# One-hot codes and weight products of a product-key expert layer in two wide vector operations instead of four

## The edit

The codes and weights are laid side by side for each pair of tokens: `codeT` holds for a pair of tokens the high code four times and the low code once, `weightT` the high and the low half of the weight. One comparison of 80x2560 against a joint iota makes four blocks of 32 for the high one-hot and one for the low one, and one product of 80x1024 makes both weighted copies. The copy of the high codes out of PSUM becomes a broadcast copy of 80x1024. The product now waits for the comparison right before it. Semaphore `hot_f_ready` is renamed to `hot_made`.

```diff
--- before.py
+++ after.py
@@ -48,6 +48,7 @@
 SUB = 16
 SUBS = GT // SUB
 SIDE = 2
+PARTS = NP // LOW + 1
 ROWS = GTILES * QH
 HITS = 2 * TOPK
 LOOKUPS = ROWS * TOPK // HITS
@@ -137,8 +138,7 @@
         first.close()
 
 
-        iota_p = sb("iota_p", [CODES, NP, SIDE], F16)
-        iota_f = sb("iota_f", [CODES, LOW, SIDE], F16)
+        iota_e = sb("iota_e", [CODES, PARTS, LOW, SIDE], F16)
         iota_c = sb("iota_c", [P, CAND, HITS], F16)
         chunks = sb("chunks", [P, 5, GT])
         act_h, gated = chunks[:, 0:2, :], chunks[:, 2:5, :]
@@ -162,16 +162,16 @@
             "p (n r k) -> p n r k", n=3, k=TOPK)
         top_w = sb("top_w", [P, ROWS, TOPK])
         w_sum = sb("w_sum", [P, 2, ROWS])
-        selT = sb("selT", [CODES, 4, GT], F16)
-        hot_p = sb("hot_p", [P, 2, SUB // SIDE, NP, SIDE], F16)
-        hot_f = sb("hot_f", [CODES, 2, SUB // SIDE, LOW, SIDE], F16)
-        hot_w = sb("hot_w", [P, 2, 2, SUB // SIDE, LOW, SIDE], F16)
-
-        hit_code = hot_p[:, :, :, :, :].rearrange("p a v n t -> p (a v n t)")[:, 0:4 * CAND * HITS].bitcast(F32).rearrange(
+        codeT = sb("codeT", [CODES, GT // SIDE, PARTS, SIDE], F16)
+        weightT = sb("weightT", [CODES, GT // SIDE, 2, SIDE], F16)
+        hot = sb("hot", [P, 2, SUB // SIDE, PARTS, LOW, SIDE], F16)
+        hot_w = sb("hot_w", [P, 2, SUB // SIDE, 2, LOW, SIDE], F16)
+
+        hit_code = hot[:, :, :, :, :, :].rearrange("p a v m n t -> p (a v m n t)")[:, 0:4 * CAND * HITS].bitcast(F32).rearrange(
             "p (o c x) -> p o c x", o=2, c=CAND)
-        hit = hot_w[:, :, :, :, :, :].rearrange("p a b v f t -> p (a b v f t)")[
+        hit = hot_w[:, :, :, :, :, :].rearrange("p a v b f t -> p (a v b f t)")[
             :, 4 * ROWS * TOPK:4 * ROWS * TOPK + 2 * CAND * HITS].rearrange("p (o c x) -> p o c x", o=2, c=CAND)
-        at_f = hot_w[:, :, :, :, :, :].rearrange("p a b v f t -> p (a b v f t)")[:, 0:4 * ROWS * TOPK].bitcast(F32).rearrange(
+        at_f = hot_w[:, :, :, :, :, :].rearrange("p a v b f t -> p (a v b f t)")[:, 0:4 * ROWS * TOPK].bitcast(F32).rearrange(
             "p (r s k) -> p r s k", s=2, k=TOPK)
...
@@ -313,9 +313,9 @@
                         nc.gpsimd.tensor_copy(kept[:, rows, cols], now[:, odd, :, :]).then_inc(stats_kept[odd], 1)
 
             pool.wait_ge(attn_ready, 1)
-            nc.gpsimd.iota(iota_p[:, :, :], pattern=[[1, NP], [0, SIDE]], base=0, channel_multiplier=0,
-                           allow_small_or_imprecise_dtypes=True).then_inc(iotas_made, 1)
-            nc.gpsimd.iota(iota_f[:, :, :], pattern=[[1, LOW], [0, SIDE]], base=0, channel_multiplier=0,
+            nc.gpsimd.iota(iota_e[:, 0:PARTS - 1, :, :].rearrange("p m n t -> p (m n) t"), pattern=[[1, NP], [0, SIDE]], base=0,
+                           channel_multiplier=0, allow_small_or_imprecise_dtypes=True).then_inc(iotas_made, 1)
+            nc.gpsimd.iota(iota_e[:, PARTS - 1, :, :], pattern=[[1, LOW], [0, SIDE]], base=0, channel_multiplier=0,
                            allow_small_or_imprecise_dtypes=True).then_inc(iotas_made, 1)
             nc.gpsimd.iota(iota_c[:, :, :], pattern=[[1, CAND], [0, HITS]], base=0, channel_multiplier=0,
                            allow_small_or_imprecise_dtypes=True).then_inc(iotas_made, 1)
@@ -431,9 +431,13 @@
 
             def take_codes(n):
                 act.wait_ge(selT_psum, n + 1)
-                for k in range(2):
-                    nc.scalar.copy(selT[:, k, :], pair[1][0:CODES, k * GT:(k + 1) * GT]).then_inc(selT_taken, 1)
-                nc.scalar.mul(selT[:, 2, :], pair[1][0:CODES, 2 * GT:3 * GT], W_SCALE).then_inc(selT_taken, 1)
+                nc.scalar.copy(codeT[:, :, 0:PARTS - 1, :],
+                               pair[1][0:CODES, 0:GT].rearrange("q (v o t) -> q v o t", o=1, t=SIDE)
+                               .broadcast_to([CODES, GT // SIDE, PARTS - 1, SIDE])).then_inc(selT_taken, 1)
+                nc.scalar.copy(codeT[:, :, PARTS - 1, :],
+                               pair[1][0:CODES, GT:2 * GT].rearrange("q (v t) -> q v t", t=SIDE)).then_inc(selT_taken, 1)
+                nc.scalar.mul(weightT[:, :, 0, :], pair[1][0:CODES, 2 * GT:3 * GT].rearrange("q (v t) -> q v t", t=SIDE),
+                              W_SCALE).then_inc(selT_taken, 1)
 
             def take_gates(n, u):
                 act.wait_ge(gates_psum, n * SUBS + u + 1)
@@ -725,32 +729,32 @@
             def low_halves(n):
 
                 dve.wait_ge(selT_taken, n * 3 + 3)
-                nc.vector.scalar_tensor_tensor(out=selT[:, 3, :], in0=pair[1][0:CODES, 2 * GT:3 * GT], scalar=W_SCALE,
-                                               in1=selT[:, 2, :], op0=ALU.mult, op1=ALU.subtract).then_inc(low_ready, 1)
+                nc.vector.scalar_tensor_tensor(
+                    out=weightT[:, :, 1, :], in0=pair[1][0:CODES, 2 * GT:3 * GT].rearrange("q (v t) -> q v t", t=SIDE),
+                    scalar=W_SCALE, in1=weightT[:, :, 0, :], op0=ALU.mult, op1=ALU.subtract).then_inc(low_ready, 1)
                 dve.wait_ge(low_ready, n + 1)
 
             def one_hot(n, u):
 
-                t = slice(u * SUB, (u + 1) * SUB)
-
-                def over(k, m):
-                    return selT[:, k, t].rearrange("q (v o t) -> q v o t", o=1, t=SIDE).broadcast_to(
-                        [CODES, SUB // SIDE, m, SIDE])
-
-                def each(iota, m):
-                    return iota.rearrange("q (v f) t -> q v f t", v=1).broadcast_to([CODES, SUB // SIDE, m, SIDE])
-
+                v = slice(u * SUB // SIDE, (u + 1) * SUB // SIDE)
                 if u >= 2:
                     dve.wait_ge(gates_psum, n * SUBS + u - 1)
-                nc.vector.tensor_tensor(hot_f[:, u % 2, :, :, :], each(iota_f[:, :, :], LOW), over(1, LOW),
-                                        ALU.is_equal).then_inc(hot_f_ready, 1)
-                nc.vector.tensor_tensor(hot_p[0:CODES, u % 2, :, :, :], each(iota_p[:, :, :], NP), over(0, NP), ALU.is_equal)
-
-                dve.wait_ge(hot_f_ready, n * SUBS + u + 1)
-                for half in range(2):
-                    last = nc.vector.tensor_tensor(hot_w[0:CODES, u % 2, half, :, :, :], hot_f[:, u % 2, :, :, :],
-                                                   over(2 + half, LOW), ALU.mult)
-                last.then_inc(hot_ready, 1)
+                nc.vector.tensor_tensor(
+                    hot[0:CODES, u % 2, :, :, :, :].rearrange("q v m f t -> q (v m) f t"),
+                    iota_e[:, :, :, :].rearrange("q (v m) f t -> q v (m f t)", v=1)
+                    .broadcast_to([CODES, SUB // SIDE, PARTS * LOW * SIDE]),
+                    codeT[:, v, :, :].rearrange("q v (m o) t -> q (v m) o t", o=1)
+                    .broadcast_to([CODES, SUB // SIDE * PARTS, LOW, SIDE]),
+                    ALU.is_equal).then_inc(hot_made, 1)
+
+                dve.wait_ge(hot_made, n * SUBS + u + 1)
+                nc.vector.tensor_tensor(
+                    hot_w[0:CODES, u % 2, :, :, :, :].rearrange("q v b f t -> q (v b) f t"),
+                    hot[0:CODES, u % 2, :, PARTS - 1:PARTS, :, :].rearrange("q v o f t -> q v o (f t)")
+                    .broadcast_to([CODES, SUB // SIDE, 2, LOW * SIDE]),
+                    weightT[:, v, :, :].rearrange("q v (b o) t -> q (v b) o t", o=1)
+                    .broadcast_to([CODES, SUB // SIDE * 2, LOW, SIDE]),
+                    ALU.mult).then_inc(hot_ready, 1)
 
             def scale_values(g, j):
 
@@ -948,8 +952,9 @@
                 for t in range(SUB):
                     at = u % 2 * 512 + t * LOW
                     for half in range(2):
-                        last = nc.tensor.matmul(pair[1][:, at:at + LOW], hot_p[0:CODES, u % 2, t // SIDE, :, t % SIDE],
-                                                hot_w[0:CODES, u % 2, half, t // SIDE, :, t % SIDE], start=(half == 0), stop=(half == 1))
+                        last = nc.tensor.matmul(pair[1][:, at:at + LOW],
+                                                hot[0:CODES, u % 2, t // SIDE, 0:PARTS - 1, :, t % SIDE].rearrange("q m f -> q (m f)"),
+                                                hot_w[0:CODES, u % 2, t // SIDE, half, :, t % SIDE], start=(half == 0), stop=(half == 1))
                 last.then_inc(gates_psum, 1)
 
             def activate(g, f):
```

More of the change, by code:

```diff
@@ L221, in build @@
         low_ready = sem("low_ready")
-        hot_f_ready = sem("hot_f_ready")
+        hot_made = sem("hot_made")
         hot_ready = sem("hot_ready")
```

## The program it belongs to

```python
# xn: 4096 tokens x 256; 8 heads, 64 x 64 = 4096 pairs of keys, TOPK = 10
v1, i1 = top_k(s1, 10); v2, i2 = top_k(s2, 10)            # per token and head
vals, best = top_k(v1[..., :, None] + v2[..., None, :], 10)
expert_idx = (i1[..., :, None] * 64 + i2[..., None, :])[best]   # 0 .. 4095
scores = softmax(vals)
h = gelu(einsum('bsd,bshkd->bshk', x, W_down[expert_idx])) * scores
out = einsum('bshk,bshkd->bsd', h, W_up[expert_idx])
...
x = x + s * silu(out)        # s: the attention branch
```

## Baseline

| what | value |
|---|---|
| time, median of 3 runs | 3051.7 us (3051.11 to 3054.59) |
| the profiled execution: its own time, its span | 3051.04 us, 3049.1 us |
| busy in the span | PE 2466.5 us (81%), DVE 2513.7 us (82%), ACT 1425.5 us (47%), POOL 243.2 us (8%) |
| chain that ended last, by engine | DVE 42%, PE 40%, issue 11%, ACT 3% |
| its shares of the touched lines | L747 6%, L751 5%, L745 2% |
| high one-hot, L747, 80x2048 f16, x256 | 312.1 us, 1219 ns each, 0.0 idle before |
| products, L751, 80x512 f16, x512 | 193.2 us, 419 ns each, 0.0 idle before |
| gate matmuls, L951, x8192 | 254.2 us busy, 165.7 us idle before, of it 165.1 for hot_w of L751 |

### Profiler output for the unedited kernel

How to read it: one execution, slowest core, us unless ns; L and a number is a source line. 1 busy time by engine, 2 the same in 40 slices (tenths; PEclk the granted TensorE clock), 3 DMA queues, 4 the chain that set the end, 5 groups by cost and what they waited for, 6 DMA issues and landing times.

```text
span 3049.1 us, 55902 instructions
## 1 busy us (share of the span) xinstructions
PE 2466.5 (81%) x16608; PEld 1694.5 (56%) x16608; DVE 2513.7 (82%) x11190; ACT 1425.5 (47%) x2615; POOL 243.2 (8%) x254
## 2 busy tenths in 40 slices
PE   5988988989987178878788778887887878878879
PEld 3443444444443156666566666665656756566667
DVE  4777777777777899889898898988988889889992
ACT  3878878878888033242342323413324233242332
POOL 0000000000000101011011010110101101011010
PEclk9999999999999589989899899998998989989879
DMA  4000000000010000000000000000000000000000
GB/s 149 4 1 4 4 1 4 3 2 4 1 59 1 4 2 8 2 9 1 9 8 2 9 8 2 9 1 9 8 2 9 1 9 8 2 9 1 9 8 4
DMA packets 36428, 29.87 MB, mean 10 GB/s; under 512 B 22256, under 2 KB 35568, under 8 KB 35824
## 3 DMA queue, kind: packets, MB, share of 16 engines
q1 hardware_dynamic: 36080, 25.73, 2.8%
HBM read 21.53 MB, written 4.19 MB: 8 GB/s over the span
## 4 chain that ended last, share of the span: by engine, by line
DVE 42%; PE 40%; issue 11%; ACT 3%; DVEq 3%; DMA 1%; SPq 0%; ACTq 0%; POOL 0%; POOLq 0%
PE pair L885 11%; PE pair L866 7%; PE pair L973 7%; PE pair L962 7%; DVE hot_p L747 6%; DVE hot_w L751 5%; DVE best_at L643 3%; DVE sc L639 3%; DVE chunks L798 3%; DVE best_at L637 3%; PE pair L1007 3%; DVE hot_f L745 2%; DVE best L641 2%; DVEq L581 2%; DVE vals_at L637 1%
## 5 line engine op out<-in xcount | busy, mean ns | idle before, releaser
L973 PE MATMUL pair<-wup_sb,chunks 128*128 128x256 f32 x2048 | 557.2, 396 | 194.6 <-DVE chunks L798 114.8
L885 PE MATMUL pair<-qT,gates 128*128 128x512 f32 (+3 forms) x1536 | 613.7, 526 | 102.8 <-DVE low_now L582 101.2
L455 ACT ACTIVATE chunks<-pair 128x256 f32<-128x256 f32 x512 | 196.2, 383 | 1034.7 <-PE pair L962 1034.4
L973 PEld LDWEIGHTS pair<-wup_sb,chunks 128*128 128x128 f32 x2048 | 375.5, 193 | 355.0 <-DVE chunks L798 191.6
L962 PE MATMUL pair<-xnT,wdT 128*128 (+1 forms) x2048 | 538.3, 386 | 0.0
L885 PEld LDWEIGHTS pair<-qT,gates 128*128 128x128 f32 x1536 | 253.1, 196 | 356.0 <-issue 191.6
L582 DVE CUSTOM_DVE_ANT_0 masked<-pair,sign 128x512 f32<-128x512 f32 (+7 forms) x512 | 388.3, 758 | 67.4 <-issue 0.5
L398 ACT ACTIVATE masked<-masked,low_now 128x512 f32<-128x512 f32 (+7 forms) x512 | 395.0, 772 | 81.8 <-DVE low_now L582 69.7
L962 PEld LDWEIGHTS pair<-xnT,wdT 128*128 128x128 f32 x2048 | 394.1, 194 | 54.6
L798 DVE TENSOR_TENSOR chunks<-chunks,gates 128x256 f32<-128x256 f32 x512 | 271.2, 532 | 180.8 <-ACT chunks L455 174.4
L441 ACT ACTIVATE gates<-pair 128x512 f32<-128x512 f32 x256 | 270.8, 1058 | 263.6 <-PE pair L951 263.4
(11 more groups left out here) (115 smaller groups left out, 2748.7 us busy)
## 6 DMA issues: line engine op xcount, KB each, us to landing
gates<-in_L_attn_inputs_dram SPq DMA_DIRECT2D x4, 1024.0 KB, 9.5
wup_sb<-in_L_ffn_W_down_dram SPq DMA_DIRECT2D x1, 4096.0 KB, 18.6
wup_sb<-in_L_ffn_W_up_dram SPq DMA_DIRECT2D x1, 4096.0 KB, 12.3
x_in<-in_L_attn_inputs_dram SPq DMA_DIRECT2D x16, 256.0 KB, 3.1
out_dram<-y SPq DMA_DIRECT2D x16, 256.0 KB, 2.6
wvu_sb<-in_L_attn_WV_up_dram SPq DMA_DIRECT2D x1, 1024.0 KB, 18.9
wvd_sb<-in_L_attn_WV_down_dram SPq DMA_DIRECT2D x2, 512.0 KB, 18.8
wqk<-in_L_attn_WQ_dram SPq DMA_DIRECT2D x16, 64.0 KB, 2.1
```

The costliest lines, as they stand in the source:

```text
L885: last = nc.tensor.matmul(pair[k][:, c + at:c + at + m], kz[:, odd, h, i * P:(i + 1) * P], qT[:, odd, i * P + at:i * P + at + m], start=Tr ...
L973: last = nc.tensor.matmul(pair[3][:, j * 512:j * 512 + E], gated[:, f % 3, j * P:(j + 1) * P], wup_sb[:, f, :], start=(f == 0), stop=(f == ...
```

## On the chip

Change in run time: +0.47%.

The changed kernel takes 3066.25 us (median of 5 runs, 3062.94 to 3069.84) where the kernel before takes 3051.78 us (3051.11 to 3054.59): the ratio is 1.0047 with the interval [1.0034, 1.0060], 14.5 us slower. The page of its profiled execution (3066.25 us, span 3064.4 us), its busy line, chain, and the groups of the two merged operations (line, engine, operation, tiles, shapes, count; busy us, mean ns; idle before and its releaser).

A forecast was written before the change was run, and what follows sets the result against it. The prediction took VectorE to bound the gates stage, with TensorE waiting. Adding 11 us for the fourfold copy and taking off 4 us for faster sub-blocks gave about 7 us more, 3059 us; it predicted 3058 us, range 3044 to 3068.

The forecast's parts named there:

- The forecast of 6 us more: Whole kernel: 3058 us predicted; chances: slower 0.45, within 0.2% 0.33, faster 0.22.
- The copy, forecast at 0.68 us per group and 11 us: ScalarE's fourfold copy of the high codes, for which VectorE idles: 1.06 us against about 0.38, in each of 16 groups.
- The sub-block, forecast at 2.13 us in place of 2.14: Gates stage on VectorE: comparison 1.49 us, gap 0.04 and product 0.60; two operations fewer, one overlap lost.
- The strongest way to the other side: Gates stage: product starts without lost overlap or gap; sub-block 2.00 us, 36 us less, near 3028 us; faster 0.22.
- The 4 us that the faster sub-blocks were to give: Gates stage on VectorE: about 0.01 us less in each of 256 sub-blocks, 4 us less in all.

## Review

### Why the prediction had the direction and missed more than half of the size

**The main cause.** The change made the kernel slower through two costs outside the operations that it merged. ScalarE's fourfold copy of the high codes, 80x1024 out of PSUM, takes 1.01 us where the narrow one takes 0.38, and lengthens VectorE's wait for the codes from 0.77 to 1.41 us: 0.64 us in each of 16 groups, 10 us. And VectorE gets two stalls of 0.45 and 0.20 us per group in the selection instructions of the expert slices, which the change does not touch: they set the later slices back by 0.58 us in each of the loop's 15 passes, 9 us. To show it, both were taken away from the changed kernel: 32 empty VectorE instructions ahead of the group loop, and one copy of the high codes in place of four, which leaves out the gates of every expert whose high code is 32 or more. That kernel took 3047.5 us beside 3070.3 us of the changed kernel and 3052.1 us of the kernel before on the same chip, 0.62% less than the changed kernel by the ratios and level with the kernel before (ratio 0.9990 [0.9980, 1.0001]). How the sum splits is read from the traces, by the place in the group at which the time is lost. By the times alone the stalls are worth 2 to 7 us: with the empty instructions alone the ratio to the kernel before was 1.0041, with the comparison of the last sub-block split as well it was 1.0029, and the changed kernel's was 1.0047 and, on another chip, 1.0052.

**The forecast of 6 us more, in the range 3044 to 3068.** Measured were 14.5 us more, 3066.25 us: slower, as forecast, and inside the range, but the forecast is less than half of the measured difference. That the time lies in the range, by 2 us, is the width of the range and some luck: 9 us of the cost were in no term of the sum, and in the profiled execution the first group happened to start 3.2 us earlier than in that of the kernel before. On another chip the changed kernel took 3070.3 us.

**The copy, forecast at 0.68 us per group and 11 us.** It came as 0.64 us and 10 us. The argument was that VectorE stands idle for ScalarE's copies, so what is added to them is added to the group. The wide copy put alone into the kernel before cost 11.6 us (ratio 1.0038 [1.0024, 1.0053]), with the same wait of 1.41 us; its groups also lost 0.5 us where TensorE's clock came back later, which the changed kernel does not have.

**The sub-block, forecast at 2.13 us in place of 2.14.** It is 2.12 us. The forecast put 4 us on it, but 0.01 us in 256 sub-blocks is 2.6 us; the 0.02 us measured are 5 us. Two operations fewer save 0.07 us each, and the product now waits for the operation right ahead of it: the comparison must run to its recorded end, 1.48 us, and 0.04 us pass. Without such a wait the next operation starts 0.08 us before that end. The Trainium skill says, in VectorE: DVE Perf Modes, section "The DRAIN you can't avoid", that eight chained tensor_copy took the same time with a semaphore after each as with one at the end, and that a next operation that is not held starts earlier. The second shows here: an 80x512 comparison is followed 0.34 us after its start by an operation that does not wait for it. For the first the measurement differs, and it decides: an operation that waits for its neighbour starts 0.04 us after the recorded end of 0.42 us, 0.12 us later than one that does not. The strongest way to the other side, that this overlap would not be lost and the time be 3028 us, did not come about. That a removed operation is worth something when no such wait comes with it was shown by merging only the two products: 2.07 us per sub-block and 12.8 us less in all (ratio 0.9958 [0.9945, 0.9972]).

**The 4 us that the faster sub-blocks were to give.** They did not arrive in the changed kernel: from the first to the last comparison a gates stage takes 34.72 us on the mean before and 34.73 changed. The comparison now waits for the gate matmuls, 3.0 us over 13 groups, as TensorE was at the low clock of 1.2 GHz for more of that stretch. Views by stretch of one group, 3 to 13 and 13 to 23 us after `low_halves` (PE, PEld, DVE, ACT and POOL busy, then the granted clock), before:

```profile
1569.30:1579.30 10.00, 3.81 (x125) 3.40 (x121) 9.76 (x20) 5.25 (x7) 0.00 (x0) 0.55 0.20 55
1579.30:1589.30 10.00, 8.99 (x168) 7.54 (x169) 10.00 (x21) 6.46 (x9) 0.00 (x0) 0.76 0.01 2
```

and changed:

```profile
1570.20:1580.20 10.00, 3.83 (x124) 3.41 (x120) 9.61 (x14) 5.33 (x7) 0.00 (x0) 0.50 0.19 54
1580.20:1590.20 10.00, 9.28 (x154) 7.81 (x155) 9.65 (x10) 5.62 (x8) 0.00 (x0) 0.67 0.01 2
```

VectorE loses its full second stretch (10.00 to 9.65 us busy) as TensorE gets longer (8.99 to 9.28) at a granted clock of 0.67 for 0.76. Over the first 35 us after `low_halves` the clock is low for 14.7 us of a group before and 17.1 us changed. The kernel with the 32 empty instructions bears this out: there it is low for 14.7 us again, the comparison waits 0.6 us over 13 groups for 3.0, and the stage takes 34.49 us, so that 0.23 us a group, near 4 us in all, do come. They are lost again in the first slices, where the clock returns: slice 10 stands 0.05 us behind that of the kernel before. The clock itself was not set by any run, so its part is read from traces.

**The step that failed: the sum had no term for the instruction stream.** The sum was 11 us for the copy less 4 us for the sub-blocks; it costed operations and waits by semaphores only. The change takes 32 instructions out of VectorE's stream ahead of the group loop, and with that every instruction of the loop moves. The two stalls in the changed kernel's trace, the second between a load of match values and the replacement that belongs to it:

```profile
1640.88 0.09 DVE L647 MATCH_VALUE_LOAD best_at<-best,sc 128x8 f32 x1 [0.45 <-issue]
...
1654.49 0.17 DVE L643 MATCH_REPLACE8 cand<-vals,cand 128x27 f32<-128x27 f32 x1
1654.57 0.08 DVE L643 MATCH_VALUE_LOAD cand<-vals,cand 128x8 f32 x1
1654.86 0.18 DVE L643 MATCH_REPLACE8 cand<-vals,cand 128x27 f32<-128x27 f32 x1 [0.20 <-issue]
```

Elsewhere the replacement follows at 0.07 us, here at 0.29 us, with nothing to wait for. Putting 32 empty instructions ahead of the loop took both stalls out of every pass and brought the period from 126.27 to 125.73 us. That the place of the instructions decides is thereby shown. That the stalls are ones of fetching instructions is argued, from where the instruction packets stand in the traces. The DMA packets that carry instructions are on the pages of the profile (packets, MB, share); nearly all of queue 14 have 8192 bytes. Before and changed:

```profile
q14 instruction: 191, 1.56, 0.2%
```

```profile
q14 instruction: 176, 1.44, 0.1%
```

In the expert slices the 8192-byte packets stand some 128 instructions of VectorE apart, and in the changed kernel about 32 instructions later in the pass than before: at 60.2, 74.9, 88.9 and 109.9 us after `low_halves` in one group, where the kernel before has them at 56.1, 69.5, 85.0 and 97.0. In both traces of the changed kernel each of the 30 stalls, 15 of either kind, ends 0.6 to 1.0 us ahead of such a packet, at the second and third of these places. With the 32 empty instructions they are back at 56.9, 70.3, 85.7 and 97.8 us, and no stall is left. Why the stream stalls at two of the new places and at none of the old ones stays open. The Trainium skill says, in Runtime: NRT & Kernel Launch, section "Instruction fetch mechanics", that instructions come in blocks of 16 KiB, 256 instructions, and that crossing into the next is mostly hidden. The measurement differs in the size for VectorE, 8192 bytes and about 128 instructions, and agrees in the other: crossing was hidden at the old places and at two of the four new ones, and cost 0.45 and 0.20 us a pass at the others. In total time, putting the places back alone moved the ratio only from 1.0047 [1.0034, 1.0060] to 1.0041 [1.0027, 1.0056], which by itself settles nothing; it was the run without both costs that did.

**The rival cause, VectorE's longer turn of the loop.** The turn is the jump back to the loop's start. VectorE's idle there grew from 1.5 to 2.6 us per group, the largest difference between the two traces, and it costs nothing. The branch stands 2.8 us before VectorE's first instruction of the next pass in both kernels (1601.94 to 1604.71 us before, 1603.91 to 1606.73 us changed). Before, VectorE's sequencer, which reads the instructions and hands them to the engine, reached the branch while the last high one-hot still ran, as the products waited only for the low one-hot, long done. In the changed kernel it must first wait for the comparison, and starts the turn with only the last product left to hide it. But TensorE's own turn ends later than VectorE's in both, and its first expert product starts at 46.17 and 46.24 us into the group. With 31 empty instructions ahead of the loop and the comparison of the last sub-block alone made in two again, the idle fell to 1.55 us and the period stayed: 125.79 us, where it was 125.73 with the empty instructions and no split.

### What to carry to other kernels

Merging operations on a pipelined engine saves the small start-to-start cost only (0.07 us here); if the merge puts a consumer right behind its producer, the lost overlap and semaphore gap (0.12 us) take back the gain of nearly two removed operations, so merge the ones that keep an independent operation between. Cost the data layout that a merge needs where it is produced: a copy that another engine idles for counts in full. And when a difference shows up in code that the edit does not touch, look for "issue" idle there and put back the number of instructions in front of it before believing another cause; a difference of a few tenths of a per cent can be just that.

### What the runs showed of the hardware that was not expected

- VectorE's dense selection stream (an instruction every 0.06 to 0.14 us) stalled by 0.45 and 0.20 us a pass at two points, after the stream in front of the loop had become 32 instructions shorter; 32 empty instructions, run once, took the stalls away and 0.54 us from a loop pass on the mean. Its instruction packets here are of 8192 bytes, one for some 128 instructions.
- The loop's branch costs 2.8 us from the branch to the first instruction of the next pass on VectorE, and the sequencer can start it ahead of the engine: 1.45 us of it were seen as idle when two products and most of a high one-hot were still queued, 2.6 us when one product was left. On TensorE the idle at its turn is 6.92 us before and 6.28 us changed in the group looked at. The Trainium skill says, in Runtime: NRT & Kernel Launch, section "Instruction fetch mechanics", that a taken branch whose target lies outside the current two pages forces a fetch before execution goes on; the trace agrees, with an 8192-byte instruction packet that starts 1.0 to 1.3 us after VectorE's branch in each of the 14 taken turns in both kernels, and none within 9 us of the last branch, which is not taken. The 16384-byte packets of queue 8 keep no such distance: the next one starts some 2.7 us after that branch before and 1.6 us changed.
- The moment in each group at which the granted clock returns to 2.4 GHz after TensorE's turn wandered between 48.7 and 51.9 us after `low_halves` in the kernel before, and the group's period with it, 124.2 to 125.7 us. In the two traces of the changed kernel, with groups 1.2 us longer, it stayed between 49.4 and 51.1 us.
